# Spatial attention of 8x8 windows: two windows share the partitions, scores in fp32 from q and a head-parted k

**Profiler page.** The page is one execution under the profiler, slowest core; times in us unless marked ns, Lnnn a source line. Parts: engine busy times, 40 slices in busy tenths (PEclk is TensorE's granted clock), DMA queues, the critical chain, the costliest instruction groups (busy, mean ns, idle before and its releaser), DMA issues.

```text
span 1398.7 us, 48542 instructions; the slowest of 8 cores (1390.8 to 1398.7 us)
## 1 busy us (share of the span) xinstructions
PE 1289.2 (92%) x16582; PEld 773.0 (55%) x16582; DVE 1213.7 (87%) x3498; ACT 1031.6 (74%) x1925; POOL 607.7 (43%) x1034
## 2 busy tenths in 40 slices
PE   0299999999999999999999999999999999999963
PEld 0046655565555555565556565656555556555541
DVE  1468999999999999999999999999999999999861
ACT  0166787778787877787878787878787878787843
POOL 0344444544454444444544444445444544444311
PEclk9999999999999999999999999999999999999965
DMA  1223333233323332333233323332332333323310
GB/s 57 79 57 87 83 92 86 74 86 93 82 74 87 90 82 76 88 90 85 74 88 90 84 73 90 86 86 75 88 90 78 80 89 90 84 68 78 80 39 18
DMA packets 81672, 110.95 MB, mean 79 GB/s; under 512 B 24401, under 2 KB 47153, under 8 KB 81329
## 3 DMA queue, kind: packets, MB, share of 16 engines
q1 hardware_dynamic: 70722, 96.29, 25.6%
q0 software_dynamic: 10464, 10.98, 3.7%
q10 hardware_dynamic: 240, 0.57, 0.1%
HBM read 27.07 MB, written 12.58 MB: 28 GB/s over the span
## 4 chain that ended last, share of the span: by engine, by line
PE 42%; issue 20%; DVE 20%; ACT 9%; DMA 4%; SPq 2%; DVEq 1%; ACTq 1%; POOL 0%; POOLq 0%
PE conv_ps L1037 8%; PE conv_ps L1038 7%; DMA dw_all<-dw_taps 3%; PE wide_ps L1081 3%; PE conv_ps L1040 3%; PE conv_ps L1051 2%; PE wide_ps L1121 2%; PE conv_ps L1065 2%; PE conv_ps L1149 2%; DVE hb L774 2%; PE wide_ps L1091 2%; SPq L257 2%; PE wide_ps L1141 2%; ACT hq L428 2%; DVE qk_ss L595 2%
## 5 line engine op out<-in xcount | busy, mean ns | idle before, releaser
L1037 PE MATMUL conv_ps<-xa,conv_a 128*128 128x448 f16 (+2 forms) x1152 | 419.6, 364 | 1.6 <-DVE xb L861 1.5
L1038 PE MATMUL conv_ps<-xb,conv_b 128*128 128x448 f16 (+2 forms) x1152 | 418.1, 363 | 0.7 <-issue 0.7
L966 POOL TENSOR_TENSOR o_sb<-x,fb 96x512 f32<-96x512 f32 x64 | 74.0, 1155 | 361.2 <-DVE fb L820 361.2
L1037 PEld LDWEIGHTS conv_ps<-xa,conv_a 128*128 128x128 f16 x1152 | 112.5, 98 | 89.8 <-issue 14.8
L987 POOL DMA_DIRECT2D xa<-xa x64 | 35.3, 552 | 288.2 <-ACT xa L467 288.2
L1038 PEld LDWEIGHTS conv_ps<-xb,conv_b 128*128 128x128 f16 x1152 | 113.4, 98 | 77.1 <-issue 3.3
L354 ACT ACTIVATE p_sp<-wide_ps 128x512 f32<-128x512 f32 x192 | 100.8, 597 | 56.4 <-PE wide_ps L1071 56.4
L428 ACT ACTIVATE hq<-hb 128x1536 fp8e5<-128x1536 f16 x64 | 95.0, 1484 | 64.0 <-DVE hb L774 64.0
L943 POOL TENSOR_SCALAR ln_xn<-xp,ln_r,ln_nb 128x96 f32<-128x96 f32 x256 | 110.9, 444 | 50.9 <-DVE ln_nb L589 50.9
L943 POOL TENSOR_SCALAR ln_xn<-x_pix,ln_r,ln_nb 128x96 f32<-128x96 f32 x256 | 104.9, 422 | 60.5 <-DVE ln_nb L589 60.5
L1065 PE MATMUL conv_ps<-mats,ln_xn 128*96 128x128 f32 x512 | 80.8, 281 | 43.3 <-POOL ln_xn L943 43.3
(11 more groups left out here) (126 smaller groups left out, 3094.9 us busy)
## 6 DMA issues: line engine op xcount, KB each, us to landing
stack<-qk_hi SPq DMA_DIRECT2D x192, 96.0 KB, 2.3
xp<-x_pix SPq DMA_DIRECT2D x64, 192.0 KB, 3.3
stack<-qk_hi SPq DMA_DIRECT2D x192, 64.0 KB, 2.2
xc<-x_chan SPq DMA_DIRECT2D x64, 192.0 KB, 2.5
stack<-qx_lo SPq DMA_DIRECT2D x192, 64.0 KB, 2.0
out<-o_sb SPq DMA_DIRECT2D x64, 192.0 KB, 2.6
stack<-qk_hi SPq DMA_DIRECT2D x192, 32.0 KB, 1.9
stack<-k_lo SPq DMA_DIRECT2D x192, 32.0 KB, 1.9
```

The source lines that it names most:

```text
L1037: mm(dst, conv_a[:, dy + 1, cols(dx)], shifted(xa), start=(k == 0), stop=False)
L1038: mm(dst, conv_b[:, dy + 1, cols(dx)], shifted(xb), start=False, stop=False)
```

**Starting point.**

- time, median of 3 runs: 1398.84 us (1397.48 to 1399.57)
- the profiled execution: its time, its span: 1400.26 us, 1398.7 us
- busy: TensorE (PE), VectorE (DVE), ScalarE (ACT), GpSimd (POOL): 1289.2, 1213.7, 1031.6, 607.7 us
- convolution matmuls, lines 1037 and 1038 (busy): 419.6, 418.1 us
- exponential of the spatial scores, line 354: 192 of 597 ns
- low halves of q, DVE line 708: 128 of 745 ns
- fp16 copies of q and k, ACT lines 382, 408, 393: 64 each of 722, 719, 630 ns
- low half of k, POOL line 959; doubled v, line 952: 64 each of 1170, 1040 ns
- division of v, DVE line 810: 64 of 958 ns
- queues: hardware, software: 96.29 MB, 10.98 MB

**Computes.**

```python
q = q / jnp.clip(jnp.linalg.norm(q, axis=-1, keepdims=True), 1e-12)
k = k / jnp.clip(jnp.linalg.norm(k, axis=-1, keepdims=True), 1e-12)
attn_ch = jnp.einsum('bhcn,bhdn->bhcd', q, k) * temperature
attn_sp = jnp.einsum('bhcn,bhcm->bhnm', q, k)          # 64 x 64 a head and window
attn_sp = attn_sp + bias[None]                         # relative position bias a head
attn_ch = jax.nn.softmax(attn_ch, axis=-1)
attn_sp = jax.nn.softmax(attn_sp, axis=-1)
out = jnp.einsum('bhcd,bhdn->bhcn', attn_ch, v)
out = jnp.einsum('bhcn,bhnm->bhcm', out, attn_sp)
```

**Modification.** Windows 2i and 2i+1 now lie on partitions 0 to 63 and 64 to 127 of the scores, and the two heads of a pair lie side by side in the free dimension. k is parted by six DMAs a unit into `kx`, fp32, where for each window one copy holds only the first head's rows and the other only the second's (the rest stays zero). The scores are fp32 matmuls of unsplit q (32 channels by 64 pixels) with 128 columns of `kx`. The bias is one matmul a pair: `rel_both` holds its high part on the lower 64 rows and its low part on the upper 64, and `fold16` adds the two. v is turned undoubled, and `vz` has a zeroed copy for each head. weigh_v has twice as many matmuls, over 64 pixels each, in two PSUM banks. The DMAs of `move_thirds` go from GpSimd's queue to SyncE's.

```diff
-        stack = sb("stack", [3 * PC, 2, PAIRS, QW + PX], FP16)
+        kx = sb("kx", [C, 2, NW, 2, NP])
+            def part_heads(n):
+                after(sp, "kn", n)
                 after(sp, "sp", n - 2, PAIRS)
+                for h in range(HEADS):
+                    rows_h = slice(h * HD, (h + 1) * HD)
+                    sp.dma_start(kx[rows_h, n % 2, :, h % 2, :], per_window(kn[rows_h, :])).then_inc(s_kx[n % 2], 16)
...
             def weighted_v(m):
                 after(act, "ups", m)
-                nc.scalar.activation(u_sb[:, :], wide_ps[0:C, 0, :], ACT.Copy).then_inc(done["u_sb"], 1)
+                nc.scalar.activation(u_sb[:, :].rearrange("p (w h n) -> p h w n", h=2, n=NP),
+                                     wide_ps[0:C, 0:2, 0:PX // 2].rearrange("p h (w n) -> p h w n", n=NP),
+                                     ACT.Copy).then_inc(done["u_sb"], 1)
...
-            def q_upper_first(n):
-            def k_upper(n):
-            def q_upper_second(n):
-            def q_lower(n, par):
-            def mask_inverse(s):
-            def double_v(s):
-            def k_lower(n):
...
+            def divide_v(s):
                 after(dve, "rz_sp", s)
+                after(dve, "vps", s)
+                turned = turn_ps[:, 0, 0:NQ * C].rearrange("p (w r a d) -> p w r a d", r=PAIRS, a=2, d=HD)
                 for par in range(2):
+                    nc.vector.tensor_tensor(
+                        vz[:, :, par, :].rearrange("p w (r a d) -> p w r a d", a=2, d=HD)[:, :, :, par, :],
+                        turned[:, :, :, par, :],
+                        rz_sp[:, :, :, par].rearrange("p r w -> p w r").unsqueeze(3)
+                        .to_broadcast([128, NW // 2, PAIRS, HD]), ALU.mult).then_inc(done["vz"], 1)
...
-            def scores(s, r):
+            def scores(s):
                 for w in range(NW):
-                    last = mm(wide_ps[:, r, w * NP:(w + 1) * NP], stack[:, s % 2, r, w * 2 * NP:(w + 1) * 2 * NP],
-                              stack[:, s % 2, r, QW + w * NP:QW + (w + 1) * NP], start=False, stop=(w == NW - 1))
-                last.then_inc(done["sp"], 1)
+                    half, col = w % 2 * NP, w // 2 * 2 * NP
+                    for r in range(PAIRS):
+                        ch = slice(r * PC, (r + 1) * PC)
+                        last = mm(wide_ps[half:half + NP, r, col:col + 2 * NP], qn[ch, s % 2, w * NP:(w + 1) * NP],
+                                  kx[ch, s % 2, w, :, :].rearrange("p a n -> p (a n)"),
+                                  start=False, stop=(w >= NW - 2))
+                        if w == NW - 1:
+                            last.then_inc(done["sp"], 1)
             def biases(s):
                 for r in range(PAIRS):
-                    for half in (rel_hi, rel_lo):
-                        mm(per_window(wide_ps[:, r, :]), ident16[:, :],
-                           half[:, r, :].unsqueeze(1).to_broadcast([128, NW, NP]),
-                           start=(half is rel_hi), stop=False)
+                    mm(wide_ps[:, r, :].rearrange("p (w n) -> p w n", n=2 * NP),
+                       fold16[:, :, :].rearrange("p h n -> p (h n)"),
+                       rel_both[:, 2 * r:2 * r + 2, :].rearrange("p a n -> p (a n)").unsqueeze(1)
+                       .to_broadcast([128, NW // 2, 2 * NP]), start=True, stop=False)
             def weigh_v(m):
-                for w in range(NW):
-                    for r in range(PAIRS):
-                        last = mm(wide_ps[r * PC:(r + 1) * PC, 0, w * NP:(w + 1) * NP],
-                                  vz[:, w, r * PC:(r + 1) * PC], p_sp[:, m % 2, r, w, :], start=True, stop=True)
+                for w in range(NW // 2):
+                    for par in range(2):
+                        for r in range(PAIRS):
+                            for h in range(2):
+                                px = slice(h * NP, (h + 1) * NP)
+                                last = mm(wide_ps[r * PC:(r + 1) * PC, h, w * NP:(w + 1) * NP],
+                                          vz[px, w, par, r * PC:(r + 1) * PC], p_sp[px, m % 2, r, w, par, :],
+                                          start=(par == 0), stop=(par == 1))
...
-                for w in range(NW):
-                    last = mm(turn_ps[:, w // 4, (w % 4) * C:(w % 4 + 1) * C],
-                              v_twice[:, w, :, :].rearrange("p a n -> p (a n)"),
-                              ident[0:C, 0:C], start=True, stop=True, is_transpose=True)
-                last.then_inc(done["vps"], 1)
+                to_pixels(turn_ps[:, 0, :], v_sb[:, s % XB, :]).then_inc(done["vps"], 1)
```

More of the change, by code:

```diff
@@ L98, in metaformer_block_kernel @@
         b1_f, b2_f = sb("b1_f", [128, MT]), sb("b2_f", [C, 1])
[L99 to L104, removed]
+        rel_rows = sb("rel_rows", [128, HEADS, WS * SIDE])
+        rel_max = sb("rel_max", [128, HEADS])
+        rel_shift = sb("rel_shift", [128, HEADS, NP])
+        rel_hi = sb("rel_hi", [128, HEADS, NP], FP16)
+        rel_both = sb("rel_both", [128, HEADS, NP], FP16)
+        fold16 = sb("fold16", [128, 2, NP], FP16)
         rel_bias = rel_rows[:, :, :].rearrange("p r (a b) -> p r a b", b=SIDE)[:, :, ::-1, WS - 1::-1]
@@ L120, in metaformer_block_kernel @@
         v_sb = sb("v_sb", [C, XB, PX])
-        v_twice = sb("v_twice", [C, NW, 2, NP])
         qk_sq = sb("qk_sq", [C, 2, PX])
@@ L129, in metaformer_block_kernel @@
         qk_r = sb("qk_r", [C, 2, NW])
-        qn = sb("qn", [C, PX])
+        qn = sb("qn", [C, 2, PX])
         kn = sb("kn", [C, PX])
[L132 to L135, removed]
-        stack = sb("stack", [3 * PC, 2, PAIRS, QW + PX], FP16)
+        kx = sb("kx", [C, 2, NW, 2, NP])
         qT = sb("qT", [128, NW // 2, C])
         kT = sb("kT", [128, NW // 2, C])
[L140 to L144, removed]
+        p_sp = sb("p_sp", [128, 2, PAIRS, NW // 2, 2, NP])
+        z_sp = sb("z_sp", [128, PAIRS, NW // 2, 2])
+        rz_sp = sb("rz_sp", [128, PAIRS, NW // 2, 2])
+        vz = sb("vz", [128, NW // 2, 2, C])
         g_ch = sb("g_ch", [C, NW, PC])
@@ L179, in metaformer_block_kernel @@
         s_thirds = [sem(f"s_thirds{i}") for i in range(2)]
-        s_stack = sem("s_stack")
-        names = ("cva cvb cvc q_sb k_sb v0 v1 v2a v2s v_twice qsq ksq qss kss qkcl qkln qky qkta qktb qkr qn kn "
-                 "qx_hi qx_lo k_hi k_lo tq tk qT kT sp p_sp z_sp rz_sp rzm gps g_ch gm_ch gs_ch "
+        s_kx = [sem(f"s_kx{i}") for i in range(2)]
+        names = ("cva cvb cvc q_sb k_sb v0 v1 v2a v2s qsq ksq qss kss qkcl qkln qky qkta qktb qkr qn kn "
+                 "tq tk qT kT sp p_sp z_sp rz_sp gps g_ch gm_ch gs_ch "
                  "e_ch z_ch rz_ch a_ch aT_ch vps vz ups u_sb attps att_sb yps x1 x2ps x2q hps h16 hb16 hq fps f16 "
@@ L191, in after @@
                 eng.wait_ge(done[name], (unit + 1) * per)
-        qx_hi = qk_hi[:, 0:QW].rearrange("p (w a n) -> p w a n", a=2, n=NP)
-        k_hi = qk_hi[:, QW:QW + PX]
-        STACKED = 5 * PAIRS
         def after_latest(eng, *steps):
@@ L211, in metaformer_block_kernel, with parted @@
         THIRDS = 5
+        PARTED = HEADS
+        def parted(eng, unit):
+            if 0 <= unit < N:
+                eng.wait_ge(s_kx[unit % 2], 16 * PARTED * (unit // 2 + 1))
         def grid(ap):
@@ L230, in last_units @@
             return *units(t)[3:], (t - 2 if t > LAST_SLOTS[0] else -1)
-        FILLS = 4
+        FILLS = 6
         PREPS = 6
@@ L248, in load_chan, with move_thirds @@
                     sp.dma_start(xc[:, u % CB, :], x_chan[u]).then_inc(s_xc[u % CB], 16)
-            q_cols, k_cols, all_cols = slice(0, QW), slice(QW, QW + PX), slice(0, QW + PX)
-            def move(n, name, per, group, src, src_cols, cols):
-                after(sp, name, n, per)
+            def part_heads(n):
+                after(sp, "kn", n)
                 after(sp, "sp", n - 2, PAIRS)
-                for r in range(PAIRS):
-                    sp.dma_start(stack[group * PC:(group + 1) * PC, n % 2, r, cols],
-                                 src[r * PC:(r + 1) * PC, src_cols]).then_inc(s_stack, 16)
+                for h in range(HEADS):
+                    rows_h = slice(h * HD, (h + 1) * HD)
+                    sp.dma_start(kx[rows_h, n % 2, :, h % 2, :], per_window(kn[rows_h, :])).then_inc(s_kx[n % 2], 16)
+            def move_thirds(a):
+                after(sp, "xh_hi", a)
+                side = a % 2
+                sp.dma_start(xa[C:128, side, :], xa[E:2 * E, side, :]).then_inc(s_thirds[side], 16)
+                sp.dma_start(xb[C:128, side, :], xa[0:E, side, :]).then_inc(s_thirds[side], 16)
+                for dy in STEPS:
+                    r0, r1 = max(0, -dy), WS - max(0, dy)
+                    sp.dma_start(per_window(xr[(dy + 1) * E:(dy + 2) * E, side, :])[:, :, r0 * WS:r1 * WS],
+                                 per_window(xa[2 * E:C, side, :])[:, :, (r0 + dy) * WS:(r1 + dy) * WS])\
+                      .then_inc(s_thirds[side], 16)
```

(133 more changed lines are left out.)

8 lines of the change are left out of this document (removed).

**Outcome.** Run time went up by 2.3%.

The kernel after takes 1431.86 us (median of 4 runs, 1428.35 to 1466.82) against 1398.89 us: a ratio of 1.0229, 95% interval 1.0198 to 1.0259, so slower by 2.3%. The profiled run took 1434.36 us, its slowest core (core 4) 1432.8 us.

A forecast was written before the change was run, and what follows sets the result against it. The prediction took TensorE to bound the kernel and summed -0.98 + 0.25 + 0.1 + 0.15 to about -0.4 us a slot, 61 times, 22 to 25 us in all. It forecast 1376 us, range 1355 to 1438.

The forecast's parts named there:

- TensorE bounds the kernel, and the work taken from the other engines is off the path: Whole steady slot: TensorE sets the time; shorter work on VectorE, ScalarE and GpSimd only lengthens their waits.
- A steady slot of 21.32 us, with TensorE busy for 20.97: One steady slot before the change: 21.32 us long, TensorE busy for 20.97 of it, VectorE for 19.96.
- Removed 0.98 us (three bias matmuls, four turns of v): TensorE's slot: three of six bias matmuls save 0.65 us, four of eight turns of v about 0.33.
- Six tiles at once: scores 0.95 us in place of 0.70, weigh_v 1.12 in place of 1.02: Spatial scores and weigh_v on TensorE: six tiles run at once, adding 0.25 us and 0.1 us a slot.
- The rival: Row halves take turns: scores 1.9 us, weigh_v 2.04, each slot gains 1.25, near 1475 us; chance of slower 0.35.
- 0.15 us of waiting for the exponentials: Before the channel weighting: three exponentials of 0.60 us stand behind the scores, against 2.05 us of other matmuls; adds 0.15 us.
- -0.4 us a slot, 22 to 25 us in all: TensorE's sum: -0.98 + 0.25 + 0.1 + 0.15, put at about -0.4 us a slot, 61 times.
- weigh_v's 96 instructions at the 11.7 ns of a run of 48: weigh_v on six tiles: 96 instructions at the channel scores' 11.7 ns each give 1.12 us, plus 0.1.

**Why the prediction was wrong.**

The forecast was 1376 us (1355 to 1438) and faster; measured was 1431.86 us, 2.3% slower. The time lies inside the range, on the other side, and that is luck: the upper part of the range stood for small matmuls that cannot overlap in the array, and they did overlap.

**The main cause of the outcome**, which the prediction did not have: TensorE ran out of instructions, which a DMA queue brings in blocks of 256. The weighting of v (weigh_v) went from 48 to 96 recorded matmuls with as many weight loads, at 10.4 ns a pair, with the 48 of the channel scores directly behind it. Where the end of a block (about 248 recorded matmuls and loads, the rest waits) fell between the 91st and the 143rd of these 144 matmuls, TensorE stood still for 1.6 to 2.7 us, 26 times between 100 and 1320 us of the span; with one of 1.1 us just behind the run that is 58 us. It went on 1.1 to 1.6 us behind the end of the block's transfer, each time. Behind some of the stops it ran at half clock; the mean clock of the slowest core went from 0.979 to 0.961, and 0.018 of 1432.8 us is 26 us. Together these are 84 us. The 0.84 us by which an undisturbed slot is shorter (19.97 to 19.13 us) make 50 us in some 60 slots, and with the 33 us lost there were 83 to account for. That is an estimate: eight more stops, six short ones and two behind 1320 us, add up to 7 us. With the channel scores moved ahead of the last convolution tile, every matmul and load kept, the kernel took 1353.63 us, 47 us under the kernel before. And the kernel before, with nothing changed but its channel scores issued twice, so that 144 matmuls stand in a row there too, has 23.4 us of such stops.

Step by step:

- *TensorE bounds the kernel, and the work taken from the other engines is off the path.* Half wrong. TensorE was the busiest, but it also waited for the others in most slots, in gaps that the busy share hides because a matmul's modelled end covers them. In the kernel before, one slot has the network's first layer start 1.07 us behind the start of three matmuls that need 0.65:

```profile
716.32 0.81 PE L1040 MATMUL conv_ps<-xr,conv_r 102*128 102x512 f16 x3
717.39 0.81 PE L1141 MATMUL wide_ps<-x2q,w1T 96*128 96x512 fp8e5 x3 [0.26 <-ACT x2q L403]
```

  After, the same two starts are 0.65 us apart (719.58 and 720.23). Over the middle slots the median distance was 0.86 us before and is 0.65 after; that the three fp16 copies taken from ScalarE did this is argued. The chain of waits, shares of the span by engine, had said it. Before, and then with the channel scores moved:

```profile
PE 42%; issue 20%; DVE 20%; ACT 9%; DMA 4%; SPq 2%; DVEq 1%; ACTq 1%; POOL 0%; POOLq 0%
```

```profile
PE 90%; DMA 4%; ACT 2%; SPq 2%; issue 1%; DVE 1%; POOLq 0%; DVEq 0%; ACTq 0%
```

- *A steady slot of 21.32 us, with TensorE busy for 20.97.* Wrong: that stretch was longer than a slot. From projection to projection it is 19.97 us. The sum of differences did not use it, but the share did.
- *Removed 0.98 us (three bias matmuls, four turns of v).* About right: 0.88 us (biases from 1.29 to 0.74, v by the 0.33 foreseen).
- *Six tiles at once: scores 0.95 us in place of 0.70, weigh_v 1.12 in place of 1.02.* Right: 1.05 and 1.00 us. The rival, in which the two row halves of the array take turns and the scores need 1.9 us, did not come. The Trainium skill, "TensorE: Matmul & The Clock Gate", section "Part 3: Packing small matmuls — row/col tiling", says that matmuls on different tile positions run at the same time in one array; the trace agrees here, since 48 score matmuls of 128 columns took 1.05 us, 22 ns each, where the estimate for three at a time was 1.9 / 48 = 40 ns.
- *0.15 us of waiting for the exponentials.* Did not come: the channel weighting waited 2.1 us in the whole run, 1.8 before.
- *-0.4 us a slot, 22 to 25 us in all.* Mis-added, and mis-sized for an undisturbed slot. The four terms (-0.98, 0.25, 0.1, 0.15) make -0.48, which is 29 us over 61 slots. Measured was -0.84: the terms as they came out (-0.88, 0.35, -0.02, 0) make -0.55, and most of the rest is two waits of TensorE that the sum put at nothing, the 0.21 us above and 0.13 us ahead of the network's second layer (0.32 us between two starts before, 0.19 after; medians).
- *weigh_v's 96 instructions at the 11.7 ns of a run of 48, and no other way to slower than matmuls taking turns in the array.* This is the step that failed. The sum was made of durations of groups and put the supply of instructions at nothing. It did not ask whether they could go on coming at that pace once 144 matmuls and as many loads stood in a row. They could not: 58 us of stops and an estimated 26 us for the half clock stood against 50 us saved.

The slower result was not caused by the small DMA packets that part k by head: with k parted for the first two units only it took 1425.47 us and stopped for 51.6 us, against 52.6, at the channel scores. Nor was it caused by the new tile shapes or the DMAs' new queue: the reordered kernel has them all and is faster than the kernel before, and the kernel before with doubled channel scores has none and stops.

Left open: when a block is asked for. In the 27 stops counted, the block's transfer starts 0.2 to 1.7 us (median 0.6) after weigh_v's start, wherever the block's end lies in the run, and TensorE goes on 3.0 to 4.0 us after weigh_v's start. What sets the transfer off is not in the trace. Why it does not start sooner, though TensorE had entered the preceding block up to 6 us before, was not tried.

**What to carry to other kernels.**

A split of small matmuls into more of them is paid twice: in time on the array, which tiles can hide, and in instructions, which they can't. Divide TensorE's matmuls and loads by the transfers of the instruction queue; when TensorE's waits called "issue" stand at multiples of that number, pull the dense groups apart with long matmuls before touching the work itself: here order alone was worth 78 us. And a TensorE that is 92% busy may still be held by another engine, so read its start-to-start gaps and the chain of waits, not its share.

**What the runs showed of the hardware that had not been expected.**

- A stop of about 2 us costs more than itself where the clock falls behind it: 2.41 us at 671.51 was followed by a stretch at 0.50; 1.99 us at 733.22 was not.
- A VectorE instruction waited for one on GpSimd. The network's bias (128x512 f16, 192 instructions) took 532 ns on average in the kernel before and 343 ns in the changed one. The mean hides two kinds. Before, 135 of them lie beside no GpSimd instruction and take 342 ns on average. The other 57 lie beside GpSimd's k_lo (the low half of k, which the change takes out), take 982 ns on average, and every one of them ends 158 to 162 ns after k_lo does. One slot before, then ScalarE's instruction that waits for the bias, before and after (its idle time stands last):

```profile
719.63 1.17 POOL L959 TENSOR_TENSOR k_lo<-kn,qk_hi 96x512 f16<-96x512 f32 x1
719.97 1.52 DVE L774 TENSOR_SCALAR hb<-h,b_f 128x512 f16<-128x512 f16 x3
```

```profile
L428 ACT ACTIVATE hq<-hb 128x1536 fp8e5<-128x1536 f16 x64 | 95.0, 1484 | 64.0 <-DVE hb L774 64.0
```

```profile
L413 ACT ACTIVATE hq<-hb 128x1536 fp8e5<-128x1536 f16 x64 | 94.9, 1483 | 27.6 <-DVE hb L752 27.6
```

- In the kernel before with the channel scores issued twice, again 57 lie beside k_lo, but many start later in it and take 589 ns on average; a slot without a stop was 0.20 us shorter than in the kernel before itself, with 48 more recorded matmuls in it. That the first made the second is argued from this, not shown: no run took k_lo away by itself.
- The Trainium skill, "SBUF — State Buffer", section "SBUF: two separate sides", says that VectorE and GpSimd share one pair of ports, and that between a GpSimd operation and a VectorE operation in a 2-port mode or with two SBUF inputs, the one that starts first holds the pair for its whole instruction and the other waits. The 57 instructions that end 0.16 us behind k_lo agree with that; in which mode this VectorE instruction ran no run shows.
